# One recurrent and mixture-of-experts layer: class sizes ahead of the last places, a reordered tail, one transfer of x a block

## What was changed

- The class sizes (`class_sizes`) are taken on VectorE between the two halves of the last group's `places`; `places_found` is the second half. `project(1, 3)` moves into the table's wait on TensorE.
- x and the output move in one transfer a block, where there were two; the tiles of x lie in another order in SBUF, which `x_at` undoes, and `add_back` reads `back` and the bank in that order.
- The gate of the last block is computed in the last step, into `gate_t` itself, and not in the tail.
- In the tail, TensorE computes two states of block FAR ahead of the last `decay`; VectorE does no addition before the last block's states; five banks, where there were four, hold copies of x from block 4 on; OWN changes from (0, 1, 14, 15) to (0, 13, 14, 15), and GpSimd's products are divided otherwise around its two `gate_out`.

Changes of the same kind in reads of `xs`, and the count in the last wait for stores, are left out below.

```diff
@@ -54,8 +54,9 @@
     slots = nc.dram_tensor("slots", [NC * REGION + SPARE * P, WORDS], F32)
     mixed = nc.dram_tensor("mixed", [NT * P + PADS * P, P], F32)
-    xb = x.rearrange("(n s) (c p) d -> n c p s d", s=2, p=P)
-    ob = out.rearrange("(n s) (c p) d -> n c p s d", s=2, p=P)
+    xb = x.rearrange("(n s) (c p) d -> n p (s c) d", s=2, p=P)
+    ob = out.rearrange("(n s) (c p) d -> n p (s c) d", s=2, p=P)
     gb = mixed[0:NT * P, :].rearrange("(n p j) d -> n p j d", p=P, j=TILES)
     with ExitStack() as ctx:
...
@@ -214,18 +215,22 @@
         def last_of_pair(v):
             return min(2 * v + 2, SLOTS)
+        def x_at(t):
+            return t - t % TILES + t % 2 * 2 + t % TILES // 2
         def lent(b):
             return 0 <= b < LENT
         FAR = blocks - 2
-        OWN = (0, 1, FAR, FAR + 1)
+        OWN = (0, FAR - 1, FAR, FAR + 1)
         LEFT = tuple(b for b in range(blocks) if b not in OWN)
         def held(b):
-            return (misc_ps[b % 2] if b < 4 else (misc_ps[0], misc_ps[1], y_ps[1], state_ps)[b % 4])
+            return misc_ps[b % 2] if b < 4 else (misc_ps[0], misc_ps[1], y_ps[1], state_ps, h_ps[0])[(b - 4) % 5]
         BY_POOL = (1, 3)
...
@@ -238,9 +243,7 @@
         @block.sync
         def _(sp):
             def load_x(b):
-                for c in range(2):
-                    t = TILES * b + 2 * c
-                    sp.dma_start(xs[:, t:t + 2, :], xb[b, c]).then_inc(block_in[b], 16)
+                sp.dma_start(xs[:, TILES * b:TILES * b + TILES, :], xb[b]).then_inc(block_in[b], 16)
             for b in range(GB):
                 load_x(b)
...
@@ -285,9 +288,7 @@
             def store(b):
                 sp.wait_ge(summed, b + 1)
-                for c in range(2):
-                    t = TILES * b + 2 * c
-                    sp.dma_start(ob[b, c], xs[:, t:t + 2, :]).then_inc(stored, 16)
+                sp.dma_start(ob[b], xs[:, TILES * b:TILES * b + TILES, :]).then_inc(stored, 16)
             for b in range(len(back)):
                 load_back(b)
...
@@ -316,6 +317,9 @@
         def q_of(b):
             return q_dec[:, :, :] if b + 1 < blocks else q_dec2
+        def gate_of(b):
+            return (gate[b % 2] if b + 1 < blocks else gate_t)[:, :, :]
         def o_of(b):
             return o[:, :, :] if b + 1 < blocks else o2
...
@@ -327,10 +331,10 @@
             wait(eng, o_n_done, m + 1)
             wait(eng, gate_done, m + 1)
             wait(eng, go_turned, m)
-            eng.tensor_tensor(go[:, :, :], o_n[:, :, :], gate[m % 2][:, :, :], ALU.mult).then_inc(go_done, 1)
+            eng.tensor_tensor(go[:, :, :], o_n[:, :, :], gate_of(m), ALU.mult).then_inc(go_done, 1)
         def gate_back(eng, b, done):
-            eng.wait_ge(block_in[b], 16 * 3)
+            eng.wait_ge(block_in[b], 16 * 2)
             if b < FAR:
                 eng.wait_ge(attn_done, b + 1)
                 attn = row[:, TILES * b:TILES * b + TILES, 0:P]
...
@@ -462,13 +466,12 @@
             query_decay(pool, FAR + 1)
             for i in range(TILES):
                 outer(pool, FAR + 1, i)
-            for b in LEFT[:4]:
-                gate_back(pool, b, gated_pool)
+            gate_back(pool, LEFT[0], gated_pool)
             gate_out(pool, FAR)
-            for b in LEFT[4:-2]:
+            for b in LEFT[1:7]:
                 gate_back(pool, b, gated_pool)
             gate_out(pool, FAR + 1)
-            for b in LEFT[-2:]:
+            for b in LEFT[7:]:
                 gate_back(pool, b, gated_pool)
         @block.scalar
...
@@ -632,13 +635,14 @@
                 step(k)
             def hold(b):
-                if b < 4:
-                    wait(act, summed, b - 1)
-                    wait(act, cross_added, FAR + 1 if b == 1 else 0)
-                else:
-                    wait(act, cross_added, FAR + 2 if b == 6 else 0)
-                    wait(act, qs_done, 4 * blocks if b == 7 else 0)
-                    wait(act, summed, {4: 3, 5: 4}.get(b, b - 3) if b not in (6, 7) else 0)
+                if b == 1:
+                    act.wait_ge(cross_added, FAR + 1)
+                elif b == 6:
+                    act.wait_ge(cross_added, FAR + 2)
+                elif b in (7, 8):
+                    act.wait_ge(qs_done, 4 * blocks)
+                elif b >= 2:
+                    act.wait_ge(summed, b - 1 if b < 6 else b - 4)
                 act.activation(held(b)[:, :].rearrange("p (t d) -> p t d", d=P), xs[:, TILES * b:TILES * b + TILES, :],
                                ACT.Copy).then_inc(x_held, 1)
...
@@ -648,23 +652,22 @@
             wait(act, e_done, 3 * blocks)
             hold(0)
             keep_go(FAR - 1, turn_ps)
-            keep_attn(FAR - 1, h_ps[1])
             squares(FAR)
-            hold(1)
             turned_query(FAR + 1, y_ps[1])
             head_ln(FAR)
             head_rstd(FAR)
+            keep_attn(FAR - 1, h_ps[1])
+            hold(1)
+            keep_go(FAR, turn_ps)
+            squares(FAR + 1)
             hold(2)
             hold(3)
-            keep_go(FAR, turn_ps)
-            squares(FAR + 1)
-            hold(4)
             head_ln(FAR + 1)
             head_rstd(FAR + 1)
-            for b in range(5, 10):
+            for b in range(4, 9):
                 hold(b)
             keep_go(FAR + 1, turn_ps)
-            for b in range(10, blocks):
+            for b in range(9, blocks):
                 hold(b)
         @block.vector
...
@@ -805,6 +808,10 @@
                 dve.wait_ge(counted, g + 1)
                 dve.tensor_tensor(class_row[:, :], route_ps[:, 0:NC], class_at[:, :], ALU.add).then_inc(route, 1)
                 dve.tensor_tensor(seen[:, :], seen[:, :], group[:, GB, :], ALU.add).then_inc(route, 1)
+            def places_found(g):
+                r = ROUTE * g + 19
+                now = upto_now[:, :, :].rearrange("p (g i) c -> p g i c", i=4)
                 dve.wait_ge(route, r + 9)
                 dve.tensor_tensor(group_base[:, :, :], group[:, 0:GB, :],
                                   class_row[:, :].rearrange("p (a c) -> p a c", a=1).broadcast_to([P, GB, NC]),
...
@@ -821,8 +828,7 @@
                 wait(dve, tokens_kept, 1)
                 dve.tensor_copy(place_u[:, GT * g:GT * g + GT], place_f[:, :]).then_inc(places_done, 1)
-            def slot_table():
+            def class_sizes():
                 dve.wait_ge(totals_done, 1)
                 dve.tensor_copy(count[:, :], route_ps[0:NC, 32:33]).then_inc(table, 1)
                 dve.wait_ge(table, 1)
...
@@ -832,6 +838,9 @@
                 dve.tensor_reduce(tiles_of[:, :], fills[:, :], AX_X, ALU.add).then_inc(table, 1)
                 dve.wait_ge(table, 4)
                 dve.tensor_copy(tiles_row[:, :], tiles_of[:, :].broadcast_to([NC, P])).then_inc(tiles_counted, 1)
+            def slot_table():
                 dve.wait_ge(fills_summed, 1)
                 dve.tensor_copy(pad_at[:, :], route_ps[0:1, 0:NC]).then_inc(pads_known, 1)
                 dve.tensor_scalar(ended[:, :], route_ps[:, 64:64 + NC], iota_p[:, 0:1], None, ALU.is_le).then_inc(table, 1)
...
@@ -907,8 +916,8 @@
             def gate_silu(b):
                 wait(dve, gate_t_done, b + 1)
-                wait(dve, go_done, b - 1)
-                dve.scalar_tensor_tensor(out=gate[b % 2][:, :, :], in0=gate_t[:, :, :], scalar=1.0, in1=proj[b % 2][:, :, CO:CO + P],
+                wait(dve, go_done, b - 1 if b + 1 < blocks else 0)
+                dve.scalar_tensor_tensor(out=gate_of(b), in0=gate_t[:, :, :], scalar=1.0, in1=proj[b % 2][:, :, CO:CO + P],
                                          op0=ALU.add, op1=ALU.mult).then_inc(gate_done, 1)
             def gated(b):
...
@@ -926,8 +935,9 @@
                 else:
                     dve.wait_ge(gated_pool, LEFT.index(b) + 1)
                 dve.wait_ge(x_held, b + 1)
-                dve.tensor_tensor(xs[:, TILES * b:TILES * b + TILES, :], held(b)[:, :].rearrange("p (t d) -> p t d", d=P),
-                                  back[b % len(back)], ALU.add).then_inc(summed, 1)
+                dve.tensor_tensor(xs[:, TILES * b:TILES * b + TILES, :].rearrange("p (s c) d -> p s c d", s=2),
+                                  held(b)[:, :].rearrange("p (s c d) -> p s c d", s=2, c=2),
+                                  back[b % len(back)].rearrange("p (c s) d -> p s c d", s=2), ALU.add).then_inc(summed, 1)
             def keep_slots(v):
...
@@ -992,17 +1003,21 @@
                 stats_of(b)
             spread(3)
             places(1)
+            places_found(1)
             for b in range(8, 12):
                 low(b)
             shift_of(3)
             split_w1(1)
             top_two(2)
             places(2)
+            places_found(2)
             for b in range(12, blocks):
                 low(b)
             top_two(3)
+            places(3)
             negative_abs(0)
-            places(3)
+            class_sizes()
+            places_found(3)
             log_gate(0)
```

(29 more changed lines are left out.)

## The program it belongs to

```python
xn = layernorm(x)
# attention: 16 heads, DK = 4, DV = 8; a recurrence over the tokens of a sequence
q, k, v = xn @ Wq, xn @ Wk * DK ** -0.5, xn @ Wv
log_gate = log_sigmoid(xn @ Wg1 @ Wg2) / 16
state = state * exp(log_gate) + k (outer) v;  o = q . state          # token by token
s = (silu(xn @ Wg + bg) * layernorm_of_each_head(o)) @ Wo
# experts: each token goes to the best 2 of 8, weights = softmax of the two logits
ffn = sum over the two of  weight * (gelu(xn @ w1[e]) @ w2[e])
out = x + s * silu(ffn)
```

## Baseline

| | before |
|---|---|
| median of 3 runs | 518.1 us |
| profiled execution, its own time | 518.75 us |
| its span | 516.3 us |
| PE busy | 392.3 us (76%) |
| VectorE (DVE) busy | 336.9 us (65%) |
| GpSimd (POOL) busy | 290.0 us (56%) |
| ScalarE (ACT) busy | 278.4 us (54%) |
| stores of the output | 32 of 128.0 KB, 2.0 us from issue to landing |
| loads of x | 32 of 128.0 KB, 2.6 us from issue to landing |

### Profiler output for the unedited kernel

The page is one execution under the profiler, slowest core; times in us unless marked ns, Lnnn a source line. Parts: engine busy times, 40 slices in busy tenths (PEclk is TensorE's granted clock), DMA queues, the critical chain, the costliest instruction groups (busy, mean ns, idle before and its releaser), DMA issues.

```text
span 516.3 us, 11676 instructions
## 1 busy us (share of the span) xinstructions
PE 392.3 (76%) x3037; PEld 273.5 (53%) x3037; DVE 336.9 (65%) x806; ACT 278.4 (54%) x608; POOL 290.0 (56%) x328
## 2 busy tenths in 40 slices
PE   0533247757898989989898989999898989886642
PEld 0422222322676676757666676667576766653321
DVE  8996787667664646556574746566565746456985
ACT  0756235442647484655657474755557474744342
POOL 5638877774416455371836455472727364566972
PEclk9955555688899999999999999999999999998965
DMA  5877111332201111111111111111110110004537
GB/s 155 254 194 102 37 55 53 102 116 79 59 17 32 43 37 43 32 44 39 38 37 37 38 38 47 29 44 36 38 48 28 48 33 27 22 23 148 192 105 222
DMA packets 49853, 35.77 MB, mean 69 GB/s; under 512 B 6729, under 2 KB 45266, under 8 KB 49794
## 3 DMA queue, kind: packets, MB, share of 16 engines
q1 hardware_dynamic: 44834, 24.77, 18.5%
q0 software_dynamic: 4960, 10.27, 6.5%
HBM read 16.87 MB, written 18.14 MB: 68 GB/s over the span
## 4 chain that ended last, share of the span: by engine, by line
PE 55%; issue 13%; DVE 9%; POOL 9%; ACT 8%; SPq 5%; DMA 1%; ACTq 0%; POOLq 0%; DVEq 0%
PE y_ps L1221 16%; PE state_ps L1151 9%; PE h_ps L1211 4%; POOL slots L417 3%; PE h_ps L1213 3%; PE h_ps L1212 3%; PE turn_ps L1194 3%; SPq L267 2%; ACT L522 2%; SPq L268 2%; PE misc_ps L1088 2%; PE misc_ps L1089 2%; PE misc_ps L1090 2%; PE misc_ps L1160 2%; PE misc_ps L1128 2%
## 5 line engine op out<-in xcount | busy, mean ns | idle before, releaser
L437 POOL DMA_INDIRECT mixed<-silu,slot x91 | 89.4, 982 | 155.7 <-DVE silu L956 143.0
L1221 PE MATMUL y_ps<-w_sb,h_act 128*128 x728 | 102.4, 284 | 7.3 <-ACT h_act L560 7.2
L1221 PEld LDWEIGHTS y_ps<-w_sb,h_act 128*128 128x128 f32 x728 | 89.2, 193 | 10.5 <-issue 8.8
L946 DVE SCALAR_TENSOR_TENSOR mix<-y_ps,slot,ya 128x128 f32<-128x128 f32 x91 | 31.9, 350 | 87.1 <-ACT ya L565 87.1
L417 POOL DMA_INDIRECT slots<-row,place_u x64 | 64.5, 1008 | 30.8 <-issue 19.0
L560 ACT ACTIVATE h_act<-h_ps 128x512 f32<-128x512 f32 x91 | 54.4, 598 | 48.8 <-PE h_ps L1213 48.7
L1211 PE MATMUL h_ps<-slot_t,w_hi 128*128 128x128 f16 x364 | 71.5, 221 | 3.5 <-issue 1.6
L1151 PE MATMUL state_ps<-kv,tri 128*128 128x512 f32 x120 | 67.2, 643 | 7.7 <-DVE qs L887 6.4
L499 ACT ACTIVATE proj<-misc_ps 128x448 f32<-128x448 f32 x64 | 34.5, 541 | 70.6 <-PE misc_ps L1128 69.0
L1213 PE MATMUL h_ps<-slot_t,w_lo 128*128 128x128 f16 x364 | 71.0, 219 | 0.0
L1212 PE MATMUL h_ps<-slot_t,w_hi 128*128 128x128 f16 x364 | 70.9, 219 | 0.0
(11 more groups left out here) (270 smaller groups left out, 788.7 us busy)
## 6 DMA issues: line engine op xcount, KB each, us to landing
slot<-slots SPq DMA_DIRECT2D x91, 65.5 KB, 1.9
xs<-in_L_attn_inputs_dram SPq DMA_DIRECT2D x32, 128.0 KB, 2.6
out_dram<-xs SPq DMA_DIRECT2D x32, 128.0 KB, 2.0
slots<-pad SPq DMA_DIRECT2D x55, 65.5 KB, 2.7
back<-mixed SPq DMA_DIRECT2D x7, 256.0 KB, 3.0
mixed<-silu,slot POOLq DMA_INDIRECT x91, 2.3
w_raw<-in_L_ffn_w_dram SPq DMA_DIRECT2D x1, 1024.0 KB, 6.8
w_sb<-in_L_ffn_w_dram SPq DMA_DIRECT2D x2, 512.0 KB, 8.9
```

The lines of the kernel that those rows point to most:

```text
L437: pool.indirect_dma_start(mixed[:, :], bass.IndirectOffsetOnAxis(slot[u % RING][:, TOKEN:TOKEN + 1].bitcast(U32), 0), silu[u // 2 % SILU][ ...
L1221: m = pe.matmul(y_ps[u % 2][:, i * P:(i + 1) * P], h_act[u % 3][:, (2 * i + f) * P:(2 * i + f + 1) * P], w2_sb[f][:, bass.ds(experts[u][i] ...
```

## A guess before measuring

Slot loads were taken as bound by scatters and pad stores ending together, the tail by VectorE, fed by GpSimd, then the stores; 0.8 + 2.1 - 0.6 us, with the first stage 2.5 us in all, gave 515.5 us, range 513.2 to 517.6.

## Measured

New time over old: 1.0037, so close to no change.

| | before | changed |
|---|---|---|
| median of 12 runs each | 518.82 us (517.49 to 520.33) | 520.87 us (519.31 to 522.28) |
| ratio to before, 95% interval | | 1.0037 [1.002, 1.0053] |
| profiled execution, its own time | 518.75 us | 519.32 us |
| its span | 516.3 us | 517.6 us |
| first load of a slot issued | 126.21 us | 129.06 us |

So the slots start 2.85 us later, the last addition ends only 1.13 us later, and the span is 1.3 us longer: what comes behind the first slot load did win something, and a stage that I had put down as unharmed lost more. The timeline of the changed kernel from 76 to 131 us, GpSimd and SyncE, shows it (start, duration, engine, line, operation, [idle before]; the rows that answer to the earlier trace rows).

What follows compares the result with a forecast made beforehand.

Steps and rivals of the forecast that it cites:

- a stage that I had put down as unharmed: Ahead of the expert stage, where slot loads wait for scatters and pad stores: a gain of 0.2 us at most.
- nothing in the change starts or shortens that stream: 0.2 us here at most: Ahead of the slot loads: GpSimd's scatters, about 1.26 us each, stay as they are, so the stage gains at most 0.2 us.
- the 28 pad stores can begin about 2 us earlier: Ahead of the slot loads: class sizes taken before the last group's places let the pad stores begin about 2 us earlier.
- The tail's heads: Tail, VectorE: moved gate and additions bring the last normalised heads, at 502.19 us before, about 4 us earlier.
- its discount: Tail: five gated products left instead of two, three VectorE blocks remaining; last addition near 510.9 us instead of 511.74 us.
- the term of 2.1 - 0.6 us: Output stores: last issue about 0.6 us behind the last addition, not 2.7 us; less 0.6 us for later landing.
- the allowance of 0.6 us for twice the bytes: Output stores: twice the bytes in a transfer cost perhaps 0.6 us more until the last store lands.
- The rival named: Tail: later decay and bunched stores, 4 MB from about 495 us, hold GpSimd or transfers by 4 us: 520 us; slower 0.07.

Runs made afterwards that it cites:

- the routing part alone undone in the changed kernel: The changed kernel with early class sizes, later negative_abs(0) and moved project(1, 3) undone, new tail and single transfers kept: 518.24 us, 0.9995 of before.
- the routing part alone: Kernel before with only class sizes between the halves of the last places, negative_abs(0) behind the first half and project(1, 3) in the table: 521.88 us, 1.0061.

## Looking back

### Why the prediction was wrong

**The main cause.** The change moves TensorE's last projection of the next block ahead of the three matmuls that turn the slot table's rows. That move alone, made in the kernel before, gave 521.98 us against 519.34 us, a ratio of 1.0051 [1.0033, 1.0068]; put back alone in the changed kernel, the time was 518.54 us, 0.9991 [0.9971, 1.001] of before, where the changed kernel is at 1.0037 [1.002, 1.0053]. TensorE has room for the projection there, and that misleads: its results decide in which order two other engines become ready. With the projection first, the table's rows reach VectorE 3 us later (at 97.03 us, after a wait of 3.29 us, where it waited 1.53 us). ScalarE has copied the projection by then, and its exponentials, done at 98.24 us, are ready 0.3 us before VectorE comes to them. So the two waits that VectorE had behind the rows, of 1.28 and 0.98 us, are gone, and from 97.64 to 101.72 us it runs eight instructions that read and write SBUF alone, without idle time between them or in front of them. The scatter that GpSimd begins at 97.67 us then takes 4.89 us instead of 0.96 us; GpSimd issues the scatters one behind the other, so those that follow are late, the last is issued at 125.95 us instead of 122.12 us, and the first slot is loaded at 129.06 us instead of 126.21 us.

**That VectorE holds GpSimd is shown, not only argued.** With a wait of 0.38 us put between the second and the third of these eight instructions, and all else as in the changed kernel, the scatter took 1.81 us and the first slot load came 1.5 us earlier; the time was 519.03 us, 1.0003 [0.9984, 1.0023] of before, an interval that just overlaps that of the changed kernel. In each of the five kernels with a held scatter it ended 0.83 or 0.84 us behind the last of the instructions on SBUF alone: behind the last one ahead of the gap where there was one, and in the other four behind the last outer product, although the next instruction, which reads a PSUM bank, followed without idle time. The Trainium skill, page "SBUF — State Buffer", section "SBUF: two separate sides", says that VectorE and GpSimd share one pair of SBUF ports as an exclusive lock, and that a transfer issued from GpSimd starves while it can't write its descriptors. By that rule, the traces agree as to the blocking, though the section tells of such starving under VectorE instructions in a 2-port perf mode, and here it came under instructions with two inputs in SBUF. It has the lock held for one instruction at a time; here it held over a whole run of them, up to 4.1 us.

**What makes the hold so long is not fully explained.** A scatter that began during the first outer product, at 98.86 us before the change, got through behind that one product, after 1.37 us, although three more followed without idle time. The traces show two things that go with the long hold. In the four kernels that have it, the eight instructions began right behind others, and each outer product took 671 to 674 ns; in the five others, the keys, the queries and the four outer products had begun behind idle time of 0.38 us or about 1 us, and an outer product took 682 to 685 ns, or up to 737 ns where it began next to a scatter's start. No run tests whether the idle time in front is the cause.

**The step "nothing in the change starts or shortens that stream: 0.2 us here at most" failed.** It asked whether the change makes the scatters earlier, and took it for settled that it doesn't make them later. They were known to end with the pads, at 123.07 and 123.11 us, without slack; a stream like that has to be checked for delay as well, and the length of each scatter was taken as fixed.

**The step "the 28 pad stores can begin about 2 us earlier" failed as well.** They began 1.2 us later (kernels with the old order of this stretch differ by 1.0 us among themselves). The gate's first operation had been moved behind the first half of the places, ScalarE's exponentials and copies started 2 us later with it, TensorE had a projection waiting for such a copy in front of the table's matmul, and that matmul ran at 91.84 us where it had been 90.60 us. With that operation alone put back the matmul ran at 89.78 us, but VectorE was still in the places until 91.6 us and the pads began at 92.73 us. Taking the sizes ahead of the places gained nothing either way, because the result comes back to the same in-order engine behind the same work.

**The tail's heads: the forecast that they come about 4 us earlier held, and so did most of its discount.** The last normalised heads were forecast about 4 us earlier, of which 0.8 us was to be kept. In the traces they come 1.74 us earlier in absolute time, and 4.2 us earlier counted from the end of the last expert result on VectorE (467.87 us before, 470.35 us after). The last addition, counted so, came 1.35 us earlier.

**The stores: the queue did what was forecast, but the term of 2.1 - 0.6 us is about zero, since another engine ends the program.** The last store is issued 0.41 us behind the last addition instead of 2.67 us. But the time from the last addition to the end of the span was 4.5 us before and 4.7 us after. SyncE waited 2.7 us for the last landing instead of 1.5 us; the allowance of 0.6 us for twice the bytes was half of that. And then it waited 1.4 us instead of 0.2 us for the other engines, which the forecast has nowhere. What it waited for, by the traces, is GpSimd: in all nine profiles the DRAIN at the end of GpSimd's list ends 9.2 us behind its last product. In the six kernels with one transfer a block it ends 0.2 us ahead of the end of the span, at least 0.8 us behind SyncE's own; in the three with two it ends 0.6 us ahead of it, and SyncE ends last. So, as an estimate from these traces, stores of any speed could bring only 0.6 - 0.2 = 0.4 us there, and beyond that the tail gains only what it moves GpSimd's last product forward: counted from the end of the last expert result, that came 0.8 us earlier and the end of the span 1.2 us. No run moved GpSimd's last product alone. With only the single transfers in the kernel before, the time was 0.9992 [0.9977, 1.0007] of before, and with the routing part alone undone in the changed kernel 0.9995 [0.998, 1.001]: the tail and the transfers together are worth at most about 1 us, where 2.3 us was forecast.

**The rival named was the wrong one.** It feared bunched stores and the later decay. The DMA queues together moved 299 GB/s from 499 to 514 us, where they had moved 222 GB/s, and the loss was already complete before the first slot was loaded.

### What to carry to other kernels

Where a GpSimd stream of indirect transfers sets the end of a stage, look for long runs of VectorE instructions on SBUF operands alone, without idle time between them or in front of them: moving work so that a waiting VectorE finds everything ready at once can cost more than the work moved. Before moving a matmul into a wait of TensorE, ask what the results on either side of it release, since the order in which other engines become ready changes with it. And measure a queue's backlog at the end of a program up to the end of the span, not up to the last issue, and look at which engine's closing DRAIN ends last: here it was GpSimd's, whose last product lay more than 4 us ahead of the last addition.

### What the runs showed of the hardware

- A scatter that takes 0.96 us alone took 3.88 to 4.89 us in the four kernels in which VectorE came to its eight instructions on SBUF alone without idle time, and 1.37 to 1.40 us in the four in which it had waited about 1 us ahead of the keys. It ended 0.83 to 0.84 us behind the end of the run, or behind the one outer product during which it had begun.
- It is repeatable: the routing part alone and the whole change, in two executions, both gave 4.89 us.
- VectorE lost nothing by it: its four outer products took 2.48 us while GpSimd was held and 2.54 us otherwise.
- From the last addition to the end of the span there were 4.2 to 4.7 us in all nine profiles, with 128 KB or 256 KB stores.
- In all nine profiles GpSimd's closing DRAIN ended 9.2 us behind its last product, whether two or five products followed its last `gate_out`; the span ended 0.2 to 0.6 us behind the DRAIN.
